# Expert tiles with 128-row low passes, gate's passes first, and a softplus series of six fitted terms

## The edit

Both low passes of a tile become 128-row matmuls over all rows of `gub_lo`. Gate's reads a new tile `fb_gate`, with the values in rows 0 to 63 and zeros below, up's reads `fb_up`, with zeros in rows 0 to 63. Gate's five matmuls now come first and then up's five, and each signals at its own end. ScalarE makes one copy more for each group. The softplus polynomial has six fitted coefficients, so two steps are gone from each group (`SOFT_STEPS` 14 to 12). The written orders are adapted, every projection waits for its input by itself, and GpSimd gets some waits.

```diff
-SOFT_STEPS, COMB_STEPS = 14, 11
+SOFT_STEPS, COMB_STEPS = 12, 11
+ATANH = (0.9999999999045033, 0.3333333951321292, 0.19999355623646145, 0.14310103700071852, 0.10699280287362169, 0.12196953940444993)
...
-            for upper_rows in (w1b_lo[KB:128, :], rb_lo[KB:128, :], bs[STATE:128, :], cs[STATE:128, :]):
+            for upper_rows in (w1b_lo[KB:128, :], rb_lo[KB:128, :], bs[STATE:128, :], cs[STATE:128, :], fb_gate[KB:128, :]):
                 gp.memset(upper_rows, 0.0).then_inc(s_const, 1)
+            gp.memset(fb_up[0:KB, :], 0.0).then_inc(s_const, 1)
...
                 A(fb_up[KB:128, :], mix("t2b", g)[0:KB, 0:T], ACT.Copy)
+                A(fb_gate[0:KB, :], mix("t2b", g)[0:KB, 0:T], ACT.Copy)
...
-                    V.tensor_scalar(p, s2, 1.0 / 15, None, ALU.mult).then_inc(dve_soft.mark(), 1)
-                elif n < 11:
-                    V.scalar_tensor_tensor(p, p, 1.0 / (23 - 2 * n), s2, ALU.add, ALU.mult).then_inc(dve_soft.mark(), 1)
-                elif n == 11:
-                    V.scalar_tensor_tensor(p, p, 1.0, s, ALU.add, ALU.mult).then_inc(dve_soft.mark(), 1)
-                elif n == 12:
+                    V.tensor_scalar(p, s2, ATANH[5], None, ALU.mult).then_inc(dve_soft.mark(), 1)
+                elif n < 9:
+                    V.scalar_tensor_tensor(p, p, ATANH[9 - n], s2, ALU.add, ALU.mult).then_inc(dve_soft.mark(), 1)
+                elif n == 9:
+                    V.scalar_tensor_tensor(p, p, ATANH[0], s, ALU.add, ALU.mult).then_inc(dve_soft.mark(), 1)
+                elif n == 10:
...
-                if u == "x0":
-                    x_ready(g, u)
+                x_ready(g, u)
...
-                for w in range(2):
+                for w, (hi_rows, full_sem) in enumerate(((fb_gate, gate_full.sem), (fb_up, up_full.sem))):
                     M(out[w], gua_hi[w][:, cols], fa_hi[:, :], start=True, stop=False, skip_group_check=True)
                     M(out[w], gua_lo[w][:, cols], fa_hi[:, :], start=False, stop=False, skip_group_check=True)
                     M(out[w], gua_hi[w][:, cols], fa_lo[:, :], start=False, stop=False, skip_group_check=True)
                     M(out[w], gub_hi[w][:, cols], fb_hl[:, :], start=False, stop=False, skip_group_check=True)
-
-                M(out[0], gub_lo[0:KB, cols], fb_hl[0:KB, :], start=False, stop=True, skip_group_check=True).then_inc(gate_full.sem, 1)
-                M(out[1], gub_lo[KB:128, cols], fb_up[KB:128, :], start=False, stop=True, skip_group_check=True).then_inc(up_full.sem, 1)
+                    M(out[w], gub_lo[:, cols], hi_rows[:, :], start=False, stop=True, skip_group_check=True).then_inc(full_sem, 1)
```

More of the change, by code:

```diff
@@ L81 @@
 ORDER = """
-    comb0 comb1 embed0 comb2 embed1 comb3 norm1 f0 cb0 g1 cb1 h0 f1 comb4 xn1 xt0 g0 h1 w0 xt1 f2 xt2 comb5 h2
-    comb6 w1 cb2 comb7 f3 xt3 ta w2 split h3 tb f4 y0 cb3 h4 f5 dt soft0 w3 cb4 soft1 h5 cb5 w4 f6 x0 w5 comb8
+    comb0 comb1 embed0 comb2 embed1 comb3 cb0 norm1 f0 g1 cb1 h0 f1 comb4 xn1 xt0 g0 h1 w0 xt1 f2 xt2 comb5 h2
+    comb6 w1 cb2 w2 comb7 f3 xt3 ta split h3 tb f4 y0 cb3 h4 f5 dt soft0 w3 cb4 soft1 h5 cb5 w4 f6 x0 w5 comb8
     soft2 x1 s0 d00 conv0 y1 y2 comb9 h6 soft3 comb10 f7 s1 d01 s2 soft4 store z0 x2 conv1 h7 soft5 silu0
     soft6 sz0 soft7 f8 d10 ob h8 soft8 soft9 oa gate soft10 glow f9 d11 h9 ss conv2 ow0 ow1 f10 norm2 ga
-    soft11 z1 h10 f11 soft12 gb xn2 soft13 silu1 h11 f12 d20 cum z2 sz1 d21 t2a keep silu2 t2b bc sz2 base d30
-    cpart conv3 route d31 silu3
+    soft11 z1 h10 f11 gb xn2 silu1 h11 f12 d20 cum z2 sz1 d21 t2a sz2 keep silu2 t2b bc base d30 cpart conv3
+    route d31 silu3
 """.split()
@@ L119 @@
 PROLOGUE = """
-    wproj@0 piece0@0 embed0@0 embed1@0 piece1@0 piece2@0 norm1@0 bias@0 xn1@0 piece3@0 piece4@0 wout@0 ta@0
+    wproj@0 piece0@0 embed0@0 piece1@0 embed1@0 piece2@0 norm1@0 bias@0 xn1@0 piece3@0 piece4@0 wout@0 ta@0
     tb@0 dt@0 piece5@0 soft0@0 soft1@0 piece6@0 soft2@0 split@1 x0@0 soft3@0 piece7@0 ga@0 soft4@0 z0@0 x1@0
     gb@0 soft5@0 piece8@0 x2@0 soft6@0 soft7@0 conv0@0 base@0 bc@0 conv1@0 soft8@0 piece9@0 conv2@0 soft9@0
-    silu0@0 soft10@0 embed0@1 conv3@0 sz0@0 soft11@0 z1@0 silu1@0 soft12@0 silu2@0 silu3@0 embed1@1 piece10@0
@@ L124 @@
[L124 to L137, removed]
+    silu0@0 embed0@1 conv3@0 soft10@0 sz0@0 soft11@0 z1@0 silu1@0 silu2@0 silu3@0 embed1@1 piece10@0 norm1@1
+    xt0@0 z2@0 g1@0 xn1@1 cum@0 xt1@0 cpart@0 xt2@0 xt3@0 split@2 g0@0 w0@0 cb0@0 ta@1 tb@1 w1@0 cb1@0 cb2@0
@@ new lines @@
+    sz1@0 w2@0 sz2@0 dt@1 cb4@0 y0@0 soft0@1 soft1@1 cb3@0 soft2@1 w3@0 s0@0 w4@0 cb5@0 w5@0 x0@1 soft3@1
+    soft4@1 soft5@1 y1@0 y2@0 s1@0 soft6@1 x1@1 s2@0 z0@1 soft7@1 x2@1 conv0@1 oa@0 ob@0 z1@1 conv1@1 gate@0
+    conv2@1 bc@1 ss@0 soft8@1 ga@1 glow@0 silu0@1 silu1@1 ow0@0 soft9@1 soft10@1 ow1@0 base@1 soft11@1 silu2@1
+    z2@1 gb@1 conv3@1 norm2@0 embed0@2 xn2@0 embed1@2 xt0@1 norm1@2 t2a@0 t2b@0 xn1@2 xt2@1 cum@1 silu3@1 f0@0
+    sz0@1 route@0 h0@0 cpart@1 comb0@0 f1@0 xt3@1 g0@1 g1@1 cb0@1 sz1@1 h1@0 cb1@1 comb1@0 xt1@1 comb2@0 w0@1
@@ new lines @@
+    comb3@0 f2@0 cb2@1 w1@1 h2@0 ta@2 comb4@0 tb@2 f3@0 cb3@1 h3@0 comb5@0 w2@1 f4@0 cb4@1 x0@2 w3@1 y0@1 x1@2
+    w4@1 h4@0 x2@2 comb6@0 cb5@1 conv0@2 conv1@2 w5@1 dt@2 f5@0 comb7@0 soft0@2 h5@0 s0@1 y1@1 f6@0 s1@1 y2@1
+    soft1@2 h6@0 d00@0 soft2@2 soft3@2 sz2@1 f7@0 s2@1 d01@0 soft4@2 comb8@0 split@3 h7@0 f8@0 gate@1 comb9@0
+    glow@1 comb10@0 ob@1 oa@1 soft5@2 bc@2 d10@0 h8@0 f9@0 h9@0 soft6@2 d11@0 soft7@2 soft8@2 z0@2 ss@1
+    conv2@2 ow0@1 soft9@2 sz0@2 keep@0 store@0 soft10@2 f10@0 ow1@1 z2@2 soft11@2 norm2@1 z1@2 h10@0 f11@0
@@ L138 @@
+    xn2@1 h11@0 d20@0 sz1@2 cum@2 f12@0 ga@2 d21@0 t2a@1 silu0@2 t2b@1 base@2 silu1@2 sz2@2 cpart@2 d30@0
+    silu2@2 keep@1 gb@2 route@1 d31@0 conv3@2 silu3@2
 """.split()
@@ L140 @@
     comb0@6 f0@6 cb0@7 xt0@7 h0@6 f1@6 g0@7 h1@6 xt1@7 xt2@7 f2@6 g1@7 h2@6 comb1@6 w0@7 cb1@7 f3@6 w1@7 xt3@7
-    h3@6 comb2@6 cb2@7 f4@6 w2@7 y0@7 h4@6 comb3@6 cb3@7 w3@7 cb4@7 w4@7 store@6 comb4@6 d00@6 keep@7 cb5@7
+    h3@6 comb2@6 cb2@7 f4@6 w2@7 y0@7 h4@6 comb3@6 cb3@7 comb4@6 w3@7 cb4@7 w4@7 store@6 d00@6 keep@7 cb5@7
     w5@7 s0@7 f5@6 y1@7 y2@7 s1@7 h5@6 s2@7 f6@6 h6@6 f7@6 d01@6 comb5@6 comb6@6 oa@7 h7@6 ob@7 gate@7 comb7@6
@@ L171, in latest @@
             if any(BANK[u, g] == b for u in units)]
-SOFT_STEPS, COMB_STEPS = 14, 11
-CONSTS = 22
+SOFT_STEPS, COMB_STEPS = 12, 11
+ATANH = (0.9999999999045033, 0.3333333951321292, 0.19999355623646145, 0.14310103700071852, 0.10699280287362169, 0.12196953940444993)
+CONSTS = 24
 class Count:
@@ L313, in build @@
         fa_hi, fa_lo, fb_hl = sb("fa_hi", [KA, T], F16), sb("fa_lo", [KA, T], F16), sb("fb_hl", [128, T], F16)
-        fb_up = sb("fb_up", [128, T], F16)
+        fb_gate, fb_up = sb("fb_gate", [128, T], F16), sb("fb_up", [128, T], F16)
         rl = sb("rl", [128, FULL + 1, ROUTED])
@@ L517, in split_lo @@
                     gp.tensor_tensor(pat_lo[:, part], patches[:, part], pat_hi[:, part], ALU.subtract).then_inc(patch_lo.sem, 1)
+                if 0 < g < BACK + 2:
+                    pool.wait_ge(patch_lo.sem, patch_lo.at(g + 1, 0))
             def norm1(g):
@@ L532, in add_base @@
                                  ALU.add).then_inc(base_ready.sem, 1)
+                if g < BACK + 1:
+                    pool.wait_ge(base_ready.sem, base_ready.at(g, 1))
             def gate_y(g, n):
```

## The program it belongs to

```python
# h: [128 images, 196 tokens, 192]
h = patches @ W.T + b + pos
x = layernorm(h)
# Mamba-2 block: projections, causal conv, scan, gate
dt = softplus(dt + dt_bias)                 # [tokens, 6 heads]
h = h + x_block(x, dt)
x = layernorm(h)
# one shared expert and three routed experts, width 384
expert(x, gw, uw, dw) = (silu(x @ gw) * (x @ uw)) @ dw
h = h + expert(x, shared) + sum(top-2 weight[e] * expert(x, routed[e]))
```

## Where the time went without the edit

| | before |
|---|---|
| median of 3 runs | 570.76 us (570.04 to 572.63) |
| the profiled execution | 571.32 us; span of its slowest core 569.3 us |
| spans of the 8 cores | 566.2 to 569.3 us |
| TensorE matmul busy | 505.8 us, 89% of the span |
| VectorE busy | 487.0 us, 86% |
| ScalarE busy | 357.8 us, 63% |
| GpSimd busy | 299.4 us, 53% |
| 260 to 320 us of the span (60 us) | TensorE 57.98, VectorE 56.72, ScalarE 42.50 us busy; clock granted 1.00 |
| 500 to 570 us of the span (70 us) | TensorE 59.60, VectorE 41.52, ScalarE 26.40 us busy; clock granted 0.98 |

### Profiler output for the unedited kernel

One profiled execution on the slowest core, in us unless ns is written; L12 is line 12 of the kernel. 1 busy time (PEld: TensorE's weight loads), 2 busy tenths in 40 slices (PEclk: granted clock), 3 DMA queues, 4 the chain that ended last, 5 costly groups with the idle time before them and its releaser, 6 DMA issues. The chain is left out here.

```text
span 569.3 us, 12628 instructions; the slowest of 8 cores (566.2 to 569.3 us)
## 1 busy us (share of the span) xinstructions
PE 505.8 (89%) x4437; PEld 357.7 (63%) x4437; DVE 487.0 (86%) x1249; ACT 357.8 (63%) x909; POOL 299.4 (53%) x348
## 2 busy tenths in 40 slices
PE   1967488799899999999999999999999999999985
PEld 1945354655568666866667666866686667666654
DVE  3879888879698999989998999899999999977653
ACT  2167477469564975777585876587567757755331
POOL 8657255324952685338733784276534654483432
PEclk9859668979899999999999999999999999999999
DMA  8664020000001200030002100120000000100000
GB/s 243 194 170 139 1 86 0 23 1 2 2 1 37 93 1 2 12 116 3 1 1 80 50 1 2 38 93 1 2 22 22 2 2 1 43 2 1 32 13 24
DMA packets 9734, 22.20 MB, mean 39 GB/s; under 512 B 1382, under 2 KB 4582, under 8 KB 9672
## 3 DMA queue, kind: packets, MB, share of 16 engines
q1 hardware_dynamic: 9672, 21.41, 12.1%
HBM read 16.59 MB, written 2.41 MB: 33 GB/s over the span
## 5 line engine op out<-in xcount | busy, mean ns | idle before, releaser
L575 POOL TENSOR_TENSOR resth_lo<-fh,resth_hi 128x8 f16<-128x8 f32 x96 | 28.6, 297 | 118.2 <-ACT fh_hi L775 118.0
L577 POOL TENSOR_TENSOR fh_lo<-fh,fh_hi 128x384 f16<-128x384 f32 x96 | 88.9, 926 | 0.0
L1014 DVE SCALAR_TENSOR_TENSOR conv<-xpad,cols,conv 128x392 f32<-128x392 f32 x96 | 82.9, 866 | 2.3
L767 ACT ACTIVATE ft<-gate 128x392 f32<-128x392 f32 x96 | 47.2, 492 | 55.6 <-PE gate L1548 53.9
L1566 PE MATMUL down<-down_hi,fh_hi 128*128 128x192 f16 x288 | 71.4, 248 | 9.4 <-DVE acc L1241 8.8
L1218 DVE SCALAR_TENSOR_TENSOR ft<-ft,gate 128x392 f32<-128x392 f32 x96 | 53.5, 557 | 23.0 <-ACT ft L767 22.6
L1568 PE MATMUL down<-down_hi,fh_lo 128*128 128x192 f16 x288 | 70.9, 246 | 0.0
L1567 PE MATMUL down<-down_lo,fh_hi 128*128 128x192 f16 x288 | 70.9, 246 | 0.0
L1227 DVE TENSOR_TENSOR fh<-ft,up 128x392 f32<-128x392 f32 x96 | 52.6, 548 | 0.5
L775 ACT ACTIVATE fh_hi<-fh 128x384 f16<-128x384 f32 x96 | 49.3, 514 | 0.0
L1324 PE MATMUL mix<-tok_hi,pat_hi 128*98 128x192 f16 x192 | 36.1, 254 | 14.8 <-ACT pat_hi L603 11.8
(11 more groups left out here) (298 smaller groups left out, 1768.3 us busy)
## 6 DMA issues: line engine op xcount, KB each, us to landing
patches<-in_patches SPq DMA_DIRECT2D x16, 588.0 KB, 5.6
out<-acc SPq DMA_DIRECT2D x8, 288.0 KB, 2.1
ft<-in_experts_gate SPq DMA_DIRECT2D x2, 384.0 KB, 3.2
fh<-in_experts_up SPq DMA_DIRECT2D x2, 384.0 KB, 3.8
acc<-h SPq DMA_DIRECT2D x8, 73.5 KB
conv<-in_tok_w SPq DMA_DIRECT2D x1, 576.0 KB, 4.2
y<-in_out_weights SPq DMA_DIRECT2D x1, 576.0 KB, 12.4
zb<-in_w SPq DMA_DIRECT2D x1, 547.0 KB, 9.6
```

The source lines that it names most:

```text
L577: gp.tensor_tensor(fh_lo[:, e % 2, k, :], fh[:, (t - 1) % 2, 0:MAIN], fh_hi[:, e % 2, k, :], ALU.subtract).then_inc(flo_ready.sem, 1)
L767: A(ft[:, t % 2, :], gate_ps[t % 2][:, 0:T], ACT.Tanh, scale=0.5).then_inc(ft_ready.sem, 1)
L1014: ins = V.scalar_tensor_tensor(out, xpad[:, k, :, tap:tap + TOKENS], col["conv_w"][:, TAPS * k + tap:TAPS * k + tap + 1], out, ALU.mult, A ...
```

## Expected

TensorE and VectorE were both taken as nearly full mid-span (57.98 and 56.72 of 60 us), so TensorE savings count nearly whole. 570.8 - 4.3 - 0.5 - 1.5 + 0.8 = 565.3 us, range 560.5 to 568.8 us.

## Timing with the edit

The kernel now needs 1.6% less time.

The changed kernel took 562.58 us (median of 4 runs, 561.46 to 563.23), the kernel before 571.46 us beside it: a ratio of 0.9838, with a 95% interval of 0.9819 to 0.9856. It is 9 us faster. The forecast was 565.3 us. In three executions, two of the kernel before and one of a kernel with an edit, four of the cores ran at a lower granted clock (0.80 to 0.85) and the time was 624 to 629 us; these are left out of all ratios and means.

What follows compares the result with a forecast made beforehand.

Steps and rivals of the forecast that it cites:

- TensorE's term: At each of 96 expert tiles, two 128-row passes take 0.495 us where the 64-row pair takes 0.54 us: 4.3 us less.
- Gate first: Gate's sum completes some 0.7 us earlier per tile; only loosens the middle, shortens the last group: 1.5 us less.
- Softplus: Two steps of 0.26 us leave each of 8 groups, 4.2 us of VectorE busy time; counted as 0.5 us less.
- The copy: One more ScalarE copy of 0.488 us per group, 3.9 us in all, of which 0.8 us counted as exposed.
- slower rival: Copy fully exposed (+3.9 us), moved steps add waits (+3.2 us), last group gives nothing: 573.1 us; chance 0.07.

## Review

### Why the forecast was right in the time and wrong in its largest term

The kernel became faster by 9 us (ratio 0.9838, 0.9819 to 0.9856), inside the forecast range of 560.5 to 568.8 us. The forecast's 565.3 us summed four terms from 570.8 us, and they do not stand as they were.

**The largest single cause is that gate is complete earlier in each tile, not the 128-row passes.** With both low passes kept at 128 rows but put behind the eight other passes, the kernel took 565.77 us (ratio 0.9895), 3 us more than the changed one at the same work on TensorE. With the old pair of 64-row passes kept, but moved between gate's passes and up's, it took 563.06 us (0.9837); with the pair at the tile's end 566.95 us (0.9912). Either way the early end is worth 3 to 4.3 us. The mean span of the eight cores over all executions says the same (2.7 to 3.2 us, and 4.6 us). How it comes about is read from the waits. The way from gate to the hidden product is tanh on ScalarE and then two VectorE products. VectorE is nearly full (some 56 of 60 us busy before and after), and a wait for the tanh is lost to it. In 240 us of the middle, four turns of the order, it waited 1.4 to 2.0 us with gate early (the changed kernel, profiled twice, and the pair in the middle, with and without the copy), and 3.3 and 4.6 us with gate late. Four turns took 1.5 us longer with gate late at full rows (240.98 against 239.57 and 239.34 us), and 1.6 us longer with the pair late (241.84 against 240.27 us).

**TensorE's term, -4.3 us: the step that failed.** The forecast read that a tile's two side-by-side 64-row passes take 0.54 us from the pass before to the next, and three ordinary steps 0.495 us, and concluded that time saved on TensorE counts nearly whole because TensorE is busy 57.98 of 60 us. The spacing is as it read it: 0.33 us now for the two low passes, 0.375 us before. But the conclusion did not hold. The kernel with the pair in the middle and the same ScalarE copies takes 563.81 us (0.9844), the changed kernel 562.58 and 563.30 us (0.9838 and 0.9843). Between these two TensorE is spared 0.72 us in a turn of 12 tiles, and 0.16 us come out in the middle turns. By the mean spans of the cores (560.04 against 558.48 and 558.93 us) full rows are worth 1.1 to 1.6 us in all, about a quarter of what TensorE is spared. So a busy share of 97% did not make TensorE's work count whole; what took up the rest was not traced. The Trainium skill (TensorEngine Tiling (Array Packing), Key Properties) says that changing the tiling mode drains TensorE; the 0.27 us on either side of the pair, against 0.165 us between ordinary passes, agree with it. The same page, under Theoretical Speedup, has up to 2x for passes of at most 64 rows. Here the two do start together, and the 0.27 us on either side of a single pair is more than the pair saves.

**Gate first, -1.5 us, counted in the last group alone.** "In the middle this only loosens the order" was wrong; it paid in the turns ahead of the last group. In the last group, where the forecast expected it, hardly anything came: ScalarE's wait for gate is 12.6 us, from 12.8 us, and the time from that group's copies to the end went from 47.16 to 46.80 us, as the mean of the cores. The waits of that stretch show where it went. VectorE's wait for the tanh did fall there, from 5.9 to 3.1 us, but its wait for the down products rose by as much, and TensorE's wait for VectorE stayed. Before, and after the change:

```profile
DVE acc L1241 <- PE down L1568: 6.2, 4, 1.9
DVE ft L1218 <- ACT ft L767: 5.9, 7, 1.4
PE down L1566 <- DVE acc L1241: 4.6, 4, 2.0
DVE acc L1241 <- DMA acc<-h: 4.5, 1, 4.5
```

```profile
DVE acc L1251 <- PE down L1575: 8.9, 8, 1.9
DVE acc L1251 <- DMA acc<-h: 5.2, 1, 5.2
PE down L1573 <- DVE acc L1251: 4.6, 4, 2.0
DVE ft L1228 <- ACT ft L777: 3.1, 6, 0.8
```

The wait for a DMA is one bound of this stretch. `acc` is stored for group 6, then filled with group 7's rows by transfers that SyncE issues one after another, and VectorE cannot go on before they have landed. Both kernels have this on the chain of work that ended last (start us, length us). Before, and after:

```profile
535.03 2.10 DMA out<-acc
542.05 1.78 DMA acc<-h
543.93 0.19 DVE acc L1241
```

```profile
525.51 2.12 DMA out<-acc
532.54 1.85 DMA acc<-h
534.48 0.19 DVE acc L1251
```

From the start of the store to VectorE's next step it is 8.90 and 8.97 us, and from the store to the end of the span 34.3 and 34.2 us. What VectorE reaches earlier it waits longer for.

**Softplus, -0.5 us.** With the two steps per group put back the kernel takes 563.91 us (0.9867), some 1.5 us more, with overlapping intervals; the mean spans give 0.9 to 1.4 us. The size was a little low. In the full turns the steps cost nothing; one profiled execution has their cost ahead of the first group's experts. The 4.2 us of VectorE time was too much as well: the mean of 0.26 us holds steps stretched to up to 0.62 us in that window, while the median step takes 0.18 us, and over the whole span these polynomial steps, from 48 to 32, went from 16.4 to 13.6 us.

**The copy, +0.8 us.** It costs 0.49 us of ScalarE a group, as forecast. Adding it alone, to the kernel with the pair in the middle, moved the ratio from 0.9837 to 0.9844, under the interval, and the mean span by 1.4 us (558.67 to 560.04 us). So the copy takes back what the full rows give.

**What the forecast left out: the written orders, 3 to 3.5 us.** With all three old orders (less the two steps gone) the kernel took 565.94 us (0.9897). The forecast gave the moves a price only in its slower rival, as a harm. As far as the mean spans tell, the three moves in the turn account for most of it. Putting `cb0` (the first decay broadcast) back alone gave 563.79 us (0.9846), and putting `w2` and `sz2` back gave 564.95 us (0.9869, with a wide interval, 0.9837 to 0.9901). By the mean spans these are 1.4 to 1.8 us and 1.7 to 2.1 us, where all old orders together are 3.0 to 3.4 us. With `w2` and `sz2` back, TensorE's wait for VectorE ahead of the down products is 2.6 us in 240 us of the middle, as it was 2.4 us before the change; the changed kernel has 0.8 us. The moves in the prologue and the epilogue were not tried alone, but by these numbers little is left for them. Nor were the waits tried alone that the change adds, those of every projection for its input and those of GpSimd.

So 3 to 4.3 us for gate's early end, 3 to 3.5 us for the orders and 0.9 to 1.5 us for the shorter series add up to 6.9 to 9.3 us, beside the measured 9, and full rows and copy cancel. That the forecast came near was luck: a term of 4.3 us, of which 1.1 to 1.6 us came, stood in for two that it had put too low or left out.

### What to carry to other kernels

When one engine's result goes through a chain of others, let the passes that feed the chain end first, even at unchanged work: it was worth 3 to 4.3 us here, and it needed no wider passes. A saving on an engine that is busy 97% of the time is not on the path for that reason alone; a variant with only that saving undone tells. A large wait in a list (21 us here) may be worth only 1 to 2 us, while one of 2 to 3 us on an engine that has no room can be worth as much. When two small terms may cancel, the mean span of all cores over all executions resolves them better than the slowest core does.

### What the runs showed of the hardware

Two 64-row matmuls on the two halves of the rows start at the same time, but cost 0.27 us before and 0.27 us after, where full-row matmuls of 392 columns step by 0.165 us. A lone pair among 128-row passes therefore takes more of TensorE than two full passes (0.375 against 0.33 us).

A VectorE product with both inputs in SBUF took 0.9 to 1.4 us longer when GpSimd's addition ran beside it. The timeline before the change, of GpSimd and then of VectorE (start us, length us):

```profile
298.59 2.07 POOL L531 TENSOR_TENSOR base<-base,rowc 98x768 f32<-98x768 f32 x1 [4.97 <-ACT base L668]
```

```profile
297.71 3.37 DVE L1014 SCALAR_TENSOR_TENSOR conv<-xpad,cols,conv 128x392 f32<-128x392 f32 x3
```

And after it:

```profile
292.52 1.95 POOL L537 TENSOR_TENSOR base<-base,rowc 98x768 f32<-98x768 f32 x1 [4.46 <-ACT base L678]
```

```profile
290.86 1.94 DVE L1024 SCALAR_TENSOR_TENSOR conv<-xpad,cols,conv 128x392 f32<-128x392 f32 x3
293.40 1.50 DVE L1051 SCALAR_TENSOR_TENSOR bs<-convt,conv 64x392 f32<-64x392 f32 x1 [0.20 <-ACT convt L705]
```

The three convolution products take 1.94 us where only their last 0.28 us meets GpSimd's addition, and 3.37 us where the addition starts in their midst; the product of 0.56 us that meets it after the change takes 1.50 us. The Trainium skill (GPSIMD Engine Reference, Key points) says that GpSimd shares its SBUF interfaces with VectorE and contends with VectorE instructions that have two SBUF inputs, and these lines agree. So VectorE's busy time holds waiting inside instructions, and its 13 us less (487.0 to 474.0 us) are only in small part less work: the convolution's 96 products fell from 82.9 to 73.6 us and the 8 products into `bs` rose from 4.5 to 9.1 us at the same work, while the softplus's polynomial steps went from 16.4 to 13.6 us. That is not the cause of the gain: with the pair in the middle VectorE was busy 480.2 us and the kernel as fast as the changed one.
